# Layer feed-forward: three of eight down products per pair as three-pass products, their tiles written by a second gelu on ScalarE

### What is the reference?

```python
for i in range(DEPTH):                      # DEPTH = 4, DIM = 128, FF = 512
    ...
    h = layer_norm(x, ln2_g[i], ln2_b[i])
    x = x + (jax.nn.gelu(h @ w1[i] + b1[i], approximate=False) @ w2[i] + b2[i])
```

### Which lines change?

In each tower layer, units 0, 2 and 4 of a pair's eight get a three-pass down product. Their gelu runs twice on ScalarE: first into `hid_hi` (float32r), then in place in PSUM; VectorE subtracts the two into `hid_lo`. GpSimd splits the three blocks of down weights once per layer. The products of these units are issued two units later than before. The output bias of the second sequence moves from behind the gelu of unit 1 to behind that of unit 0, that of the first sequence and its transposes from unit 5 to unit 6. The token block's feed-forward keeps its old form.

```diff
+FF_SPLIT = (0, 2, 4)
+FF_LAG = 2
+FF_COLS = 3 * P
+FF_ORDER = [sorted(range(s * J, (s + 1) * J), key=lambda u: u + FF_LAG - 0.5 if u in FF_SPLIT else u) for s in range(2)]
+FF_OPEN, FF_CLOSE = [o[0] for o in FF_ORDER], [o[-1] for o in FF_ORDER]
...
+                split(w2_hi[:, :], w2_lo[:, :], w_f[:, FF:FF + FF_COLS], w1_hi_ready, 2 * layer + 3, w1_split, 1)
                 stp = steps(PAIRS - 1, "la_back")
                 for s in range(2):
                     back_rstd(PAIRS - 1, stp, s)
...
+                def gelu_lo(pair, u):
+                    dve.wait_ge(g_ready, (layer * PAIRS + pair + PAIRS) * (2 * J) + (u + 1))
+                    dve.tensor_tensor(hid_lo[u % 4][:, :], bank(ZB[u % 4]), hid_hi[u % 4][:, :].bitcast(F32),
+                                      ALU.subtract).then_inc(g_split, 1)
+
                 def ff(pair, first_pair=False, last_pair=False):
+                    gelu_lo(pair, 0)
                     if not (last and last_pair):
-                        prepare(pair, ff_k(pair))
+                        prepare(pair, ff_k(pair), (0,))
                     else:
                         gate_stats(0)
+                    if not (last and last_pair):
+                        prepare(pair, ff_k(pair), (1,))
+                    gelu_lo(pair, 2)
                     if not first_pair:
                         ff_residual(pair - 1, 1)
+                    gelu_lo(pair, 4)
                     if not last_pair:
                         ff_split(pair + 1, 0)
                     ff_residual(pair, 0)
...
-                    act.activation(g[u % 4][:, :], bank(ZB[u % 4]), ACT.Gelu, bias=b1[:, u % J:u % J + 1]
-                                   ).then_inc(g_ready, 1)
+                    z, b1_u = bank(ZB[u % 4]), b1[:, u % J:u % J + 1]
+                    if u in FF_SPLIT and not tok:
+                        act.activation(hid_hi[u % 4][:, :], z, ACT.Gelu, bias=b1_u)
+                        act.activation(z, z, ACT.Gelu, bias=b1_u).then_inc(g_ready, 1)
+                    else:
+                        act.activation(g[u % 4][:, :], z, ACT.Gelu, bias=b1_u).then_inc(g_ready, 1)
...
-                    if u == 1 and not first:
+                    if u == (1 if tok else 0) and not first:
                         ff_bias(f - 1, 1)
                     if u == 5:
                         next_affine(k, 0, last, layer)
+                    if u == (5 if tok else 6):
                         ff_bias(f, 0)
...
+            def ff_down_split(f, u, opens, closes):
+
+                s, j = divmod(u, J)
+                w = slice(j * P, (j + 1) * P)
+                pe.wait_ge(g_split, (f - PAIRS) * len(FF_SPLIT) + (FF_SPLIT.index(u) + 1))
+                pe.matmul(bank(YB[s]), w2_hi[:, w], hid_hi[u % 4][:, :], start=opens, stop=False)
+                pe.matmul(bank(YB[s]), w2_hi[:, w], hid_lo[u % 4][:, :], start=False, stop=False)
+                ins = pe.matmul(bank(YB[s]), w2_lo[:, w], hid_hi[u % 4][:, :], start=False, stop=closes)
+                if closes:
+                    ins.then_inc(y_ps[s], 1)
...
+            def feed_forward(k, f, first=False, last=None, tok=False):
 
                 for u in range(2 * J):
+                    if not tok and u - FF_LAG in FF_SPLIT:
+                        ff_down_split(f, u - FF_LAG, u - FF_LAG in FF_OPEN, u - FF_LAG in FF_CLOSE)
                     if u + ff_lead < 2 * J:
                         ff_up(f, u + ff_lead)
                     elif not last:
                         ff_up(f + 1, u + ff_lead - 2 * J)
...
+                    if tok or u not in FF_SPLIT:
+                        ff_down(f, u, u % J == 0 if tok else u in FF_OPEN, u % J == J - 1 if tok else u in FF_CLOSE)
                     if u == 1 and not first:
                         pe.wait_ge(h_split[1], f + 1)
                         ff_transposes(f - 1, 1)
                     if u == 3 and last != "gating":
                         norm_transposes(k + 1, 0, k + 1)
-                    if u == 5:
+                    if u == (5 if tok else 6):
```

More of the change, by code:

```diff
@@ L159, in build @@
         w1_lo = sb("w1_lo", [P, FF], F32R)
+        w2_hi = sb("w2_hi", [P, FF_COLS], F32R)
+        w2_lo = sb("w2_lo", [P, FF_COLS], F32R)
         b1_all = sb("b1_all", [P, J])
@@ L223, in build @@
         tok_out_ready = sem2("tok_out_ready")
-        h_aff, h_hi_ready, h_split = sem2("h_aff"), sem2("h_hi_ready"), sem2("h_split")
-        w1_hi_ready, w1_split = sem("w1_hi_ready"), sem("w1_split")
+        h_aff, h_split = sem2("h_aff"), sem2("h_split")
+        w1_hi_ready, w1_split, g_split = sem("w1_hi_ready"), sem("w1_split"), sem("g_split")
         lnb_ps, b1_ready = sem("lnb_ps"), sem("b1_ready")
@@ L512, in layer_phases @@
                 pool.wait_ge(d_f, layer * 16 + 32)
-                split(w1_hi[:, :], w1_lo[:, :], w_f[:, 0:FF], w1_hi_ready, layer + 2, w1_split)
+                split(w1_hi[:, :], w1_lo[:, :], w_f[:, 0:FF], w1_hi_ready, 2 * layer + 2, w1_split)
                 with pool.Fori(1, PAIRS) as pair:
@@ L665, in split_input, with prepare @@
                                          h_hi[s].bitcast(F32), ALU.mult, ALU.subtract).then_inc(h_split[s], 1)
-            def prepare(pair, k):
+            def prepare(pair, k, slots=range(2)):
                 nxt = (pair + 1) % PAIRS
-                for s in range(2):
+                for s in slots:
                     dve.wait_ge(nT_ps[s], k + 1)
@@ L1431, in logits, with ff_down @@
                 ins.then_inc(gl_ps, 1)
-            def feed_forward(k, f, first=False, last=None):
+            def ff_down(f, u, opens, closes):
+                s, j = divmod(u, J)
+                pe.wait_ge(g_ready, f * (2 * J) + (u + 1))
+                ins = pe.matmul(bank(YB[s]), w_f[:, FF + j * P:FF + (j + 1) * P], g[u % 4][:, :],
+                                start=opens, stop=closes)
+                if closes:
+                    ins.then_inc(y_ps[s], 1)
+            def ff_down_split(f, u, opens, closes):
+                s, j = divmod(u, J)
+                w = slice(j * P, (j + 1) * P)
[3 more added lines that the diff above has]
+                ins = pe.matmul(bank(YB[s]), w2_lo[:, w], hid_hi[u % 4][:, :], start=False, stop=closes)
+                if closes:
+                    ins.then_inc(y_ps[s], 1)
+            def feed_forward(k, f, first=False, last=None, tok=False):
                 for u in range(2 * J):
+                    if not tok and u - FF_LAG in FF_SPLIT:
+                        ff_down_split(f, u - FF_LAG, u - FF_LAG in FF_OPEN, u - FF_LAG in FF_CLOSE)
                     if u + ff_lead < 2 * J:
@@ L1472, in _ @@
                 ff_up(0, u)
-            feed_forward(0, 0, first=True)
+            feed_forward(0, 0, first=True, tok=True)
             with pe.Fori(1, PAIRS - 1) as pair:
-                feed_forward(pair, pair)
-            feed_forward(PAIRS - 1, PAIRS - 1, last="attention")
+                feed_forward(pair, pair, tok=True)
+            feed_forward(PAIRS - 1, PAIRS - 1, last="attention", tok=True)
             pe.wait_ge(setup_dve, 1)
@@ L1596, in layer_phases @@
                 pe.wait_ge(d_f, layer * 16 + 32)
-                pe.wait_ge(w1_split, layer + 2)
+                pe.wait_ge(w1_split, 2 * layer + 2)
                 for j in range(J):
@@ L1607, in ff @@
                     feed_forward(layer * (2 * PAIRS) + pair + 2 * PAIRS, layer * PAIRS + pair + PAIRS, **which)
+                pe.wait_ge(w1_split, 2 * layer + 3)
                 ff(0, first=True)
```

### What did one profiled run look like?

The page is one execution under the profiler, slowest core; times in us unless marked ns, Lnnn a source line. Parts: engine busy times, 40 slices in busy tenths (PEclk is TensorE's granted clock), DMA queues, the critical chain, the costliest instruction groups (busy, mean ns, idle before and its releaser), DMA issues.

```text
span 1110.3 us, 19573 instructions
## 1 busy us (share of the span) xinstructions
PE 1042.2 (94%) x5416; PEld 756.1 (68%) x5416; DVE 776.9 (70%) x2288; ACT 743.8 (67%) x1345; POOL 682.6 (61%) x1000
## 2 busy tenths in 40 slices
PE   5999988799999999899999999799999999999998
PEld 3767655686668766786668766576766667676765
DVE  2576689775557754675557633688888888888886
ACT  2555647464566555664566555698888888898886
POOL 7733277876138652676238631586868777786956
PEclk9999999899999999999999999999999999999999
DMA  4200000001000010001000000000000000000000
GB/s 137 67 0 1 1 0 20 1 0 30 11 20 1 1 41 1 19 0 33 8 20 1 1 0 1 1 10 11 10 9 10 10 9 10 19 10 9 10 11 10
DMA packets 14030, 15.58 MB, mean 14 GB/s; under 512 B 5152, under 2 KB 10144, under 8 KB 13856
## 3 DMA queue, kind: packets, MB, share of 16 engines
q1 hardware_dynamic: 12960, 12.93, 4.0%
q0 software_dynamic: 1024, 2.10, 0.7%
HBM read 12.91 MB, written 2.11 MB: 14 GB/s over the span
## 4 chain that ended last, share of the span: by engine, by line
PE 41%; issue 18%; DVE 13%; ACT 13%; POOL 13%; POOLq 1%; DVEq 0%; DMA 0%; ACTq 0%
ACT pr L1300 6%; PE ps L1442 6%; PE ps L265 5%; PE ps L1673 5%; ACT ps L1299 4%; POOL cm L480 4%; DVE hT L1030 3%; PE ps L1497 3%; POOL rstd L342 2%; PE ps L1540 2%; PE ps L1412 2%; PE ps L1413 2%; PE ps L1414 2%; PE ps L1530 2%; PE ps L1514 2%
## 5 line engine op out<-in xcount | busy, mean ns | idle before, releaser
L1299 ACT ACTIVATE ps<-ps,c_moe 128x512 f32<-128x512 f32 x256 | 168.6, 659 | 44.6 <-DVE hT L1030 44.3
L1030 DVE TENSOR_TENSOR hT<-ps,rb 128x512 f32<-128x512 f32 x256 | 174.3, 681 | 13.3 <-PE ps L1638 12.5
L1300 ACT ACTIVATE pr<-hT,c_moe 128x512 f32<-128x512 f32 x256 | 183.5, 717 | 0.0
L1442 PE MATMUL ps<-g,w_f 128*128 128x512 f32 x320 | 164.2, 595 | 0.0
L1636 PE MATMUL ps<-x_hi,w_up_hi 128*128 (+1 forms) x256 | 148.1, 578 | 3.9 <-DVE kT L1049 2.3
L1175 ACT ACTIVATE g<-ps,b_all 128x512 f32<-128x512 f32 x128 | 86.8, 689 | 63.0 <-PE ps L1414 62.9
L340 POOL TENSOR_TENSOR st_nmean<-st_mv,minus_t 128x4 f32<-128x4 f32 x80 | 16.1, 201 | 176.1 <-DVE st_mv L647 176.1
L480 POOL TENSOR_TENSOR cm<-cm 128x136 f32<-128x136 f32 x192 | 90.8, 473 | 49.0 <-DVE cm L889 36.5
L836 DVE TENSOR_TENSOR x<-ps,x 128x512 f32 (+1 forms) x64 | 44.2, 690 | 99.1 <-PE ps L265 72.0
L1412 PE MATMUL ps<-x_hi,w_hi 128*128 128x512 f32 x160 | 103.0, 644 | 1.7 <-DVE x_lo L664 1.7
L1049 DVE TENSOR_TENSOR qT<-ps,pr 128x512 f32<-128x512 f32 x128 | 88.1, 688 | 20.1 <-ACT pr L1300 18.8
(11 more groups left out here) (159 smaller groups left out, 2580.4 us busy)
## 6 DMA issues: line engine op xcount, KB each, us to landing
w_f<-ffn_w SPq DMA_DIRECT2D x5, 515.5 KB, 3.4
w_up<-moe_up SPq DMA_DIRECT2D x4, 512.0 KB, 3.8
out<-h_tok SPq DMA_DIRECT2D x8, 256.0 KB, 2.3
rb<-ratio_rows SPq DMA_DIRECT2D x7, 256.0 KB, 4.8
w_la<-attn_w SPq DMA_DIRECT2D x4, 257.0 KB, 2.7
w_dn<-moe_dn SPq DMA_DIRECT2D x4, 256.0 KB, 4.1
w_down<-moe_down SPq DMA_DIRECT2D x1, 1024.0 KB, 9.5
x<-emb,idx POOLq DMA_INDIRECT x32, 2.5
```

The costliest lines, as they stand in the source:

```text
L1030: dve.tensor_tensor(z2[u % 2][:, :], bank(MZB[u % 4]), rb[:, turn(b)], ALU.mult).then_inc(mz2_ready, 1)
L1299: act.activation(bank(MZB[u % 4]), bank(MZB[u % 4]), ACT.Gelu, bias=b1)
L1300: act.activation(g2[u % 2][:, :], z2[u % 2][:, :], ACT.Gelu, bias=b1).then_inc(mg_ready, 1)
L1442: ins = pe.matmul(bank(YB[s]), w_f[:, FF + j * P:FF + (j + 1) * P], g[u % 4][:, :], start=(j == 0), stop=(j == J - 1))
```

### How long did it take before?

| what | value |
|---|---|
| time, median of 3 runs | 1111.13 us (1110.75 to 1113.32) |
| profiled execution: its time, its span | 1112.17 us, 1110.3 us |
| busy share of the span: TensorE (PE), VectorE (DVE), ScalarE (ACT), GpSimd (POOL) | 94%, 70%, 67%, 61% |
| one pair in the middle of a layer (409.30 to 423.50): PE, DVE, ACT, POOL busy | 14.20, 7.47, 7.58, 3.14 us of 14.20, granted clock 1.00 |
| gelu, 128x512, ACT line 1175, mean of one | 689 ns |
| 128x512 addition from PSUM, DVE line 836, mean of one | 690 ns |

### Did it help?

Run time went up by 1.7%.

The changed kernel took 1130.2 us (median of 4 runs, 1129.05 to 1133.38), the kernel before 1111.05 us: 1.0173 times the time before, 95% interval 1.0159 to 1.0187, or 19 us slower. The profiled execution has a span of 1131.1 us against 1110.3.

What follows compares the result with a forecast made beforehand. The prediction took TensorE to bound the feed-forward. Its terms, -8.2 + 4.8 + 4.0 = +0.6 us (about -1 without the handing-on), gave a forecast of no change, 1111.0 us, between 1105.5 and 1115.5.

Steps and rivals of the forecast that it cites:

- the turns of pairs: Unit 1's plain down product waits for its gelu behind two gelus and the bias: 0.4 us, 12 pairs, 4.8 us.
- the first pairs: In each layer's first pair, TensorE waits for unit 0's subtraction behind VectorE's residual work: 1.0 us, four times, 4.0 us.
- GpSimd's split of the weights falls into idle time: On GpSimd, splitting the weights was claimed to fall into idle time; no cost was entered in the sum.
- the saving: Three-pass down products on TensorE take 0.69 us instead of 0.86: 0.17 us on each of 48, 8.2 us.
- The rival named: Each of 48 products also waits about 0.1 us for its subtraction behind VectorE's residual work: about 1116 us; slower 0.22.

### Why was the prediction wrong?

The forecast was no change: 8.2 us saved on TensorE, 4.8 us lost at the turns of pairs, 4.0 us lost in the first pairs of layers. Measured were +19 us.

**The main cause.** In the first pair of each layer, VectorE's eight normalising operations, which GpSimd's split of expert weights had only just missed, are pushed into it by the one new 0.66 us operation ahead of them, the low-part tile (`hid_lo`) of unit 0. They take 5.93 us instead of 2.11, the tile of unit 2 is queued behind them, and TensorE waits 2.8 us for it in every layer, 11.1 us in all, and in three of the four layers it runs what follows at the lower clock (passes of 0.43 us instead of 0.23). With one wait added that keeps GpSimd's split behind the normalising, and all of the change left in, the kernel took 1113.27 us instead of 1130.2: 17 us.

**The step that failed** is the one on the first pairs: that VectorE is busy until 389.83, that the subtraction for unit 0 then ends at about 390.52, and that this costs 1.0 us, four times, 4.0 us, and nothing else. The wait itself came: 0.98 us in layer 2 and 0.59 to 0.65 in the others, 2.8 us together. What the forecast put at nothing is what the subtraction displaces. VectorE's next operations were taken to keep their 2.11 us when moved, and they took 5.93. The forecast also said that GpSimd's split of the weights falls into idle time. That held for the new split, as the attention part between two feed-forwards kept its 66.1 us; the old split, which began at 391.83 as VectorE's normalising ended at 391.94, was left out of the account. The first pairs took 19.5 us more than before. With GpSimd's split held back they took 1.6 us more, where the forecast had 4.0 - 2.1 (their share of the saving) = 1.9; that these agree is in part luck, as the waits for unit 0 were then 3.1 us in all and not 4.0.

**The hold.** Two of the eight operations, which read and write SBUF alone, took 2.00 and 2.43 us beside GpSimd's tensor operations and ended with them; subtractions that read one input from PSUM took 0.68 and 0.69 at such times. The Trainium skill, "SBUF — State Buffer", section "Who interferes with whom", says that VectorE and GpSimd share a pair of SBUF ports as a lock, that `tensor_scalar` can enter modes of VectorE that use both of its ports and so take the lock, and that whichever comes second blocks fully until the other has ended, while a VectorE instruction with at most one SBUF input outside those modes does not contend. The times here agree: 2.43 us instead of 0.34 for the first kind, 0.68 and 0.69 as undisturbed for the second. Which ports were held no run here shows.

**The turns of pairs**, where TensorE would wait 0.4 us for the gelu of unit 1 behind two gelus and the bias, were right in cause and size: with the output bias put back behind the gelu of unit 1 the pitch of a pair fell from 14.14 to 13.74 us.

**The saving** was slightly less than forecast: without either wait the pitch is 13.74 against 14.20 before, 0.46 us per pair for three products, where 3 x 0.17 = 0.51 was reckoned.

**The rival named** for the slow side, every product waiting a little for VectorE, did not come: 40 of 48 products wait for nothing.

**What stays open** is TensorE's clock at the start of a layer's feed-forward. The granted clock of the first 4 us was 0.60 to 0.70 in all four layers with the change, 0.61 to 0.72 in three layers before the change and with GpSimd's split held back, and 0.63 in one layer with the bias back, with 1.1 to 1.6 us between first pairs that start low and full in one kernel (before, with the split held back, and with that and the bias back). TensorE's waits just ahead looked the same (1.44 us in front of the last transposes before, with the change and with the bias back). Nothing was run that isolates it, nor why the clock fell behind the 2.8 us wait in three layers and not in the fourth. Putting the bias back gained 12 us: 4.8 at the turns and 7.0 in first pairs, where the clock was higher; why it was higher is not shown. With the split held back and the bias back together the kernel took 1104.71 us, 5.9 less than before: the pitches give 12 x 0.46 = 5.5, and the first pairs 1.1 less than before, with a full clock at the start of three layers where the kernel before had one.

### What carries over to other kernels?

Operations need not keep their duration when they are moved (2.11 us became 5.93 here): before putting something ahead of them, look at what the neighbours do in the time they are moved into, above all GpSimd beside VectorE, and at what is queued behind. Where a stage has slack on average, list the consumers in the order in which the bounding engine wants them; the tile that it wants next should not stand behind work that can be held up. A burst without a deadline, such as this weight split, can be fixed in place by one wait on the work that it must not meet: it was worth 17 us here, and the later pairs and the stretches between feed-forwards kept their times.

### What was not expected of the hardware?

A VectorE operation of 0.34 us took 2.43 us beside a GpSimd tensor operation of 2.39 us, and few got through between one GpSimd operation and the next: with four left, three were held in turn (1.66, 2.44 and 1.08 us) and they took 5.29 us together; with three left of the eight, two were held and they took 4.6. A 2.8 us pause of TensorE was followed by passes of 0.43 instead of 0.23 us in layers 1, 3 and 4 and not in layer 2. And after a wait for a gelu a plain down product took 0.96 us instead of 0.86.
